# The value-path bias row added to x on GpSimd, with a chunk ring of three and a re-cut order of work

## The diff under test

- Row bias: the two matmuls with ones leave each V' tile. The bias row is kept on all 128 partitions (`brow_bc`), and GpSimd adds it to each x tile before VectorE uses that tile in the x2 sum.
- Ring of ternary output chunks: 3 buffers instead of 4.
- Inverse deviations of the first layernorm: by pairs of tiles.
- Last tile of y: stored by SyncE instead of GpSimd.
- `N_LN2A` goes from 5 to 6, and the written-out orders of all engines are re-cut; so the second layernorm of tile 6 now stands in front of the first group of gate and up, and ternary passes 32 to 47 stand later among the `silu` pieces.

```diff
-N_LN2A = 5
+N_LN2A = 6
...
-    f8o = [sbuf(big, f"f8o{i}", [128, 2048], F8) for i in range(2)] + f8x
+    f8o = [sbuf(big, "f8o0", [128, 2048], F8)] + f8x
+    brow_bc = sbuf(big, "brow_bc", [128, E], BF16)
...
             def rstd1(t):
-                e.wait_ge(v_bn, t + 1)
-                e.tensor_scalar(out=rstd[:, t:t + 1], in0=mv[:, t, 1:2], scalar1=EPS, scalar2=None,
-                                op0=ALU.add).then_inc(g_ve, 1)
+                n = t // 2 + 1
+                e.wait_ge(v_bn, t + 1)
+                e.tensor_scalar(out=rstd[:, t - 1:t + 1], in0=mv[:, t - 1:t + 1, 1], scalar1=EPS,
+                                scalar2=None, op0=ALU.add).then_inc(g_ve, 1)
...
+            def x_bias(t):
+                if t == 0:
+                    e.wait_ge(a_brow, 1)
+                e.wait_ge(d_xr[t % 2], 16 * (t // 2 + 1))
+                e.tensor_tensor(out=x2r[t % 2][:], in0=x2r[t % 2][:], in1=brow_bc[:], op=ALU.add
+                                ).then_inc(g_xb, 1)
...
@@ tensor: vprime(t)
                 for oh in range(2):
                     for ec in range(NE):
-                        e.matmul(ps[:, oh * 512:(oh + 1) * 512],
-                                 xn_fm[:, ec, t * 128:(t + 1) * 128],
-                                 Wp[:, ec, oh * 512:(oh + 1) * 512], start=(ec == 0), stop=False)
-                    mm = e.matmul(ps[:, oh * 512:(oh + 1) * 512], ones[0:1, :],
-                                  brow[0:1, oh * 512:(oh + 1) * 512], start=False, stop=True)
+                        mm = e.matmul(ps[:, oh * 512:(oh + 1) * 512],
+                                      xn_fm[:, ec, t * 128:(t + 1) * 128],
+                                      Wp[:, ec, oh * 512:(oh + 1) * 512],
+                                      start=(ec == 0), stop=(ec == NE - 1))
...
@@ scalar: bias_row, ternary_pass(i)
-                e.activation(out=brow[0:1, :], in_=psC0[0:1, :], func=AF.Copy, bias=0.0, scale=1.0
+                e.activation(out=brow_bc[:], in_=psC0[:], func=AF.Copy, bias=0.0, scale=1.0
...
-                if i >= 4:
-                    e.wait_ge(d_f8[i % 4], 16 * (i // 4))
+                if i >= 3:
+                    e.wait_ge(d_f8[i % 3], 16 * (i // 3))
...
@@ vector: x2_sum(t)
-                e.wait_ge(d_xr[t % 2], 16 * (t // 2 + 1))
+                e.wait_ge(g_xb, t + 1)
...
@@ sync: the end
+            for hf in range(2):
+                e.wait_ge(v_y, NT + hf)
+                e.dma_start(out=y_d[S - 128:S, 512 * hf:512 * hf + 512],
+                            in_=x2l[1][:, 512 * hf:512 * hf + 512]).then_inc(d_yl, 16)
+            e.wait_ge(d_yl, 16 * 2)
```

More of the change, by code:

```diff
@@ L72, with kt_uses @@
 PT_AFTER = {6: 0, 7: 1, 8: 4, 9: 5, 12: 8, 13: 9, 14: 10, 15: 11}
-N_LN2A = 5
+N_LN2A = 6
+N_KPE = 4
+def kt_uses(hh):
+    return sum(1 for j in range(2 * N_KPE, hh + 1) if j % 3 == hh % 3)
 def p_slot(t):
@@ L236, in _build @@
     d_xd = [sem(f"d_xd{i}") for i in range(3)]
-    d_f8 = [sem(f"d_f8{i}") for i in range(4)]
+    d_f8 = [sem(f"d_f8{i}") for i in range(3)]
     d_gt = [sem(f"d_gt{i}") for i in range(2)]
@@ L346, in dt_load @@
                     e.wait_ge(a_ps, N_PASS)
-                for j in range(4):
-                    e.wait_ge(d_f8[j], 16 * (9 if i == 0 else 12))
+                for j in range(3):
+                    e.wait_ge(d_f8[j], 16 * (12 if i == 0 else 16))
                 e.dma_start(out=dt8[i][:].rearrange("p (a x) -> p a x", a=4),
@@ L351, in dt_load @@
                             ).then_inc(d_dt[i], 16)
-            rstd1(0)
             rstd1(1)
+            rstd1(3)
             ln1_xn(1)
-            rstd1(2)
-            rstd1(3)
+            rstd1(5)
             ln1_xn(3)
-            for i in range(4, 10):
-                rstd1(i)
+            rstd1(7)
             ln1_xn(5)
+            rstd1(9)
             ln1_xn(7)
-            rstd1(10)
             wvo_load(0)
+            wvo_load(1)
             ln1_xn(9)
+            wvo_load(2)
             rstd1(11)
[L367 to L370, removed]
             wvo_load(3)
-            rstd1(14)
             wvo_load(4)
             ln1_xn(11)
+            for i in range(5, 8):
+                wvo_load(i)
+            rstd1(13)
+            stage_load(0)
+            stage_load(1)
+            ln1_xn(13)
+            stage_load(2)
             rstd1(15)
[L376 to L379, removed]
             ln1_xn(15)
-            for i in range(35):
+            for i in range(3, 23):
+                stage_load(i)
+            x_bias(0)
+            stage_load(23)
+            x_bias(1)
+            for i in range(24, 35):
                 stage_load(i)
@@ L463, in _ @@
             clip(25)
+            x_bias(12)
             ternary_store(25)
@@ L473, in _ @@
             ternary_store(28)
+            x_bias(13)
             stage_load(63)
             clip(29)
+            clip(30)
             ternary_store(29)
+            x_bias(14)
+            ternary_store(30)
             stage_load(64)
-            clip(30)
+            stage_load(65)
             clip(31)
-            ternary_store(30)
-            stage_load(65)
             ternary_store(31)
-            for i in range(66, 73):
+            for i in range(66, 69):
                 stage_load(i)
-            rstd_2(6)
-            stage_load(73)
+            x_bias(15)
+            stage_load(69)
+            stage_load(70)
+            rstd_2(7)
+            for i in range(71, 74):
+                stage_load(i)
+            for i in range(8, 11):
+                rstd_2(i)
             stage_load(74)
-            rstd_2(7)
-            rstd_2(8)
             stage_load(75)
+            rstd_2(11)
             stage_load(76)
-            rstd_2(9)
+            rstd_2(12)
             stage_load(77)
-            rstd_2(10)
-            rstd_2(11)
             stage_load(78)
-            rstd_2(12)
+            rstd_2(13)
             stage_load(79)
-            stage_load(80)
-            rstd_2(13)
-            stage_load(81)
             rstd_2(14)
-            stage_load(82)
             rstd_2(15)
-            clip(32)
-            clip(33)
+            for i in range(80, 83):
+                stage_load(i)
+            for i in range(32, 35):
+                clip(i)
             ternary_store(32)
             stage_load(83)
-            clip(34)
             ternary_store(33)
@@ L564, in _ @@
             x2_load(1)
[L565 to L570, removed]
+            for c in range(NT - 1):
+                e.wait_ge(v_y, c + 1)
+                e.dma_start(out=y_d[c * 128:(c + 1) * 128, :], in_=x2l[c % 2][:]
+                            ).then_inc(d_y[c % 2], 16)
                 if c + 2 < NT:
@@ L590, in x_load, with k_trans @@
                             ).then_inc(d_x[t % 6], 16)
[L592 to L595, removed]
+            def k_trans(g, cc, hf):
+                hh = 2 * (4 * g + cc) + hf
+                e.wait_ge(v_kq, hh + 1)
+                if g:
                     e.wait_ge(p_dn, 4 * (g - 1) + cc + 1)
-                    e.dma_start_transpose(out=k_fm[cc][:, 16 * hf:16 * hf + 16, :], in_=kq[hh % 3][:]
-                                          ).then_inc(d_kt[hh % 3], 16)
+                else:
+                    e.wait_ge(a_t, PST["r", 15, 0] + 1)
+                e.dma_start_transpose(out=k_fm[cc][:, 16 * hf:16 * hf + 16, :], in_=kq[hh % 3][:]
+                                      ).then_inc(d_kt[hh % 3], 16)
             def x2_store(t):
@@ L636, in gu_load @@
                 if n < 8:
-                    for j in range(4):
-                        e.wait_ge(d_f8[j], 16 * (n + 1))
+                    for j in range(3):
+                        e.wait_ge(d_f8[j], 16 * ((4 * n + 6 - j) // 3))
                 e.dma_start(out=gt[i][:].rearrange("p (a x) -> p a x", a=2),
@@ L669, in _ @@
             x2_store(7)
+            xr_load(9)
             xd_load(5)
             x2_store(8)
-            xr_load(9)
             xr_load(10)
             x2_store(9)
+            xd_load(6)
             xr_load(11)
             x2_store(10)
+            xr_load(12)
             x2_store(11)
-            xr_load(12)
+            x2_store(12)
             xr_load(13)
-            x2_store(12)
+            xr_load(14)
             gu_load(0)
             x2_store(13)
-            xr_load(14)
+            x2_store(14)
+            xr_load(15)
             gu_load(1)
-            xr_load(15)
-            x2_store(14)
             gu_load(2)
+            xd_load(7)
             x2_store(15)
-            xd_load(6)
             gu_load(3)
-            for i in range(7, 10):
+            for i in range(8, 11):
                 xd_load(i)
             gu_load(4)
-            xd_load(10)
             xd_load(11)
+            xd_load(12)
             gu_load(5)
[L697 to L702, removed]
+            for i in range(13, 16):
+                xd_load(i)
+            for i in range(6, 16):
                 gu_load(i)
```

(347 more changed lines are left out.)

322 lines of the change are left out of this document (145 added, 177 removed).

## The computation

```python
n = layernorm(x)
q, k, v = n @ Wq.T + bq, n @ Wk.T + bk, n @ Wv.T + bv
s = (q @ k.T) / sqrt(1024)               # 2048 x 2048, only the top 32 of each row kept
x = x + softmax(top32(s)) @ v @ Wo.T + bo
n = act_quant(layernorm(x))              # 8-bit steps, one scale per row
g = silu(n @ ternary(w_gate).T)          # weights rounded to -1, 0, 1 times their mean |w|
u = n @ ternary(w_up).T                  # inner size 4096
x = x + act_quant(g * u) @ ternary(w_down).T
```

## The kernel as it stood

| what | number |
|---|---|
| PE busy over the span | 1135.3 us (95%) |
| VectorE, ScalarE, GpSimd busy | 625.7, 569.9, 256.3 us |
| PE idle for x2 of the tile before (line 898) | 14.6 us in 5 waits |
| PE idle for a normalized tile made by GpSimd, by VectorE (line 770) | 6.0 us in 3 waits, 2.6 us in 1 |
| PE idle for the transfer of up weights (line 920) | 5.7 us in 2 waits |
| load of an x tile into x2r, store of x2 (median to landing) | 6.5 us, 5.9 us |
| busy from 210 to 278 us, V' and after: PE, VectorE | 68.00 and 18.57 us of 68.00 |
| VectorE, second layernorm of a tile: two statistics passes, rounding | 680 and 673, 875 ns |
| GpSimd's last issue of y | 0.55 us |

### Its profile

One profiled execution on the slowest core, in us unless ns is written; L12 is line 12 of the kernel. 1 busy time (PEld: TensorE's weight loads), 2 busy tenths in 40 slices (PEclk: granted clock), 3 DMA queues, 4 the chain that ended last, 5 costly groups with the idle time before them and its releaser, 6 DMA issues.

```text
span 1198.6 us, 16823 instructions; the slowest of 8 cores (1189.9 to 1198.6 us)
## 1 busy us (share of the span) xinstructions
PE 1135.3 (95%) x5832; PEld 526.5 (44%) x5832; DVE 625.7 (52%) x906; ACT 569.9 (48%) x561; POOL 256.3 (21%) x344
## 2 busy tenths in 40 slices
PE   5889999999999986998999899999999999999996
PEld 2544443345444443444445344444444444444442
DVE  3727999411599999458884244323335233443200
ACT  1446897844677866557999442502215012215000
POOL 0650111140555554112242441000000000000000
PEclk9789999999999998999999899999999999999998
DMA  9798667752988688879855876474212762214730
GB/s 279 234 198 258 208 215 245 249 173 105 292 275 303 237 294 287 287 272 313 282 179 151 298 265 218 110 164 113 71 71 57 161 170 71 71 36 94 157 101 35
DMA packets 104066, 227.62 MB, mean 190 GB/s; under 512 B 55856, under 2 KB 55856, under 8 KB 91696
## 3 DMA queue, kind: packets, MB, share of 16 engines
q0 software_dynamic: 25136, 138.47, 36.0%
q1 hardware_dynamic: 70688, 72.36, 21.5%
q10 hardware_dynamic: 8160, 15.73, 4.0%
HBM read 188.83 MB, written 29.36 MB: 182 GB/s over the span
## 4 chain that ended last, share of the span: by engine, by line
PE 73%; DVE 10%; issue 8%; DMA 5%; SPq 1%; POOL 1%; ACT 1%; DVEq 0%; POOLq 0%; ACTq 0%
PE psA L920 17%; PE psA L932 17%; PE psA L961 9%; PE psC L961 9%; PE psA L825 5%; PE psA L862 5%; PE psC L898 4%; DMA xs<-x 3%; PE psA L798 3%; PE psA L836 2%; DMA ut<-scr_tu 2%; DVE fh L1751 1%; DVE qinvx L1802 1%; PE psA L865 1%; PE psT L779 1%
## 5 line engine op out<-in xcount | busy, mean ns | idle before, releaser
L920 PE MATMUL psA<-gt,qx 128*128 128x512 fp8e4 x1024 | 244.9, 382 | 5.7 <-DMA ut<-scr_tu 5.7
L932 PE MATMUL psA<-ut,qx 128*128 128x512 fp8e4 x1024 | 242.6, 380 | 0.5 <-DVE h L1868 0.5
L1324 ACT ACTIVATE sg<-psA,sclg 128x512 f32<-128x512 f32 x128 | 87.7, 685 | 309.5 <-PE psA L920 309.1
L1868 DVE SCALAR_TENSOR_TENSOR h<-psA,sclu,sg 128x512 f32<-128x512 f32 x128 | 95.8, 750 | 224.7 <-PE psA L932 199.5
L920 PEld LDWEIGHTS psA<-gt,qx 128*128 128x128 bf16 x1024 | 100.1, 98 | 126.0 <-issue 10.3
L932 PEld LDWEIGHTS psA<-ut,qx 128*128 128x128 bf16 x1024 | 100.1, 98 | 121.6 <-issue 3.0
L825 PE MATMUL psA<-xn_fm,qx 128*128 128x512 bf16 x512 | 113.0, 379 | 2.8 <-ACT qx L1212 1.7
L961 PE MATMUL psC<-dt,k_fm 128*128 128x512 fp8e4 x512 | 111.2, 379 | 0.0
L961 PE MATMUL psA<-dt,k_fm 128*128 128x512 fp8e4 x512 | 111.2, 379 | 0.0
L333 POOL TENSOR_SCALAR stg<-stg,wm,wnm 128x2048 f32<-128x2048 f32 x48 | 101.2, 2112 | 38.1 <-DMA stg<-wd_r 12.3
L1238 ACT ACTIVATE stg<-stg 128x2048 f32<-128x2048 f32 x48 | 91.4, 1905 | 0.9 <-DMA stg<-wu_r 0.9
(11 more groups left out here) (153 smaller groups left out, 1263.0 us busy)
## 6 DMA issues: line engine op xcount, KB each, us to landing
stg<-wg_r POOLq DMA_DIRECT2D x32, 1024.0 KB, 7.9
stg<-wu_r POOLq DMA_DIRECT2D x32, 1024.0 KB, 7.4
stg<-wd_r POOLq DMA_DIRECT2D x32, 1024.0 KB, 8.8
gt<-scr_tg SPq DMA_DIRECT2D x17, 512.0 KB, 6.0
ut<-scr_tu SPq DMA_DIRECT2D x17, 512.0 KB, 9.7
xs<-x SPq DMA_DIRECT2D x16, 512.0 KB, 7.0
x2r<-x SPq DMA_DIRECT2D x16, 512.0 KB, 6.5
scr_x<-x2r SPq DMA_DIRECT2D x16, 512.0 KB, 5.9
```

The lines of the kernel that those rows point to most:

```text
L920: mm = e.matmul(psA[cc % 2][:, 0:512], qx[:, c, ic, :], gt[i][:, ic * 512:(ic + 1) * 512], start=(ic == 0), stop=(ic == NE - 1))
L932: mm = e.matmul(psA[cc % 2][:, 512:1024], qx[:, c, ic, :], ut[i][:, ic * 512:(ic + 1) * 512], start=(ic == 0), stop=(ic == NE - 1))
L1324: e.activation(out=sg[cc % 2][:], in_=psA[cc % 2][:, 0:512], func=AF.Silu, bias=0.0, scale=sclg[:, c:c + 1]).then_inc(a_sg, 1)
L1868: e.scalar_tensor_tensor(out=h[cc][:, oc * 512:(oc + 1) * 512], in0=psA[cc % 2][:, 512:1024], scalar=sclu[:, c:c + 1], in1=sg[cc % 2][:], ...
```

## Measured

Run time stayed within half a per cent, down by 0.32%.

| | median | runs | ratio to before |
|---|---|---|---|
| before | 1203.01 us | 22 | |
| after | 1199.55 us | 22 | 0.9968, 95% interval 0.9957 to 0.9979 |

The change takes off 0.32%, some 3.5 to 4 us. The ratio leaves out three slow executions, one before (1342.35 us) and two after (1316.31 and 1303.88 us); in those two the cores of one die had a lower granted clock.

What follows compares the result with a forecast made beforehand. The prediction took TensorE to bound V' and VectorE to set the pace from 326 to 485 us. Its sum was 1201.3 - 13.4 - 1 - 0.5 + 3 + 1 = 1190.4; it predicted 1190.5 us, between 1184 and 1200.

Steps and rivals of the forecast that it cites:

- the likeliest case: Whole kernel: the change makes it faster by over 0.5%, given a chance of 0.72.
- The step that failed: VectorE's stage: 16 GpSimd additions of 1.2 to 2.4 us, 19 to 38 us in all, fit into GpSimd's 76 us.
- The rival: VectorE's stage: additions queue in order on GpSimd, each x2 sum 1.2 us late, 19 us, 1210 us; slower had chance 0.08.
- The matmuls with ones: V' stage: each costs 0.42 us, 32 cost 13.4 us, which come off the path whole.
- The re-cut orders: VectorE's stage: the second layernorm of one more tile moves in, 3.4 us of passes, counted as 3 us more.
- the later ternary passes of the down weights: First down product: their later place may cost 1 us.
- The end: End of the kernel: storing over SyncE takes away part of a 0.55 us issue, counted as 0.5 us less.
- The start: Start of the kernel: pairs of inverse deviations shorten GpSimd's chain, where TensorE waited 6.0 us; counted as 1 us less.

## Review

### Why the prediction was wrong

1190.5 us was forecast and 1199.55 measured. The range, 1184 to 1200, held it; the likeliest case, faster by over 0.5%, did not come about.

**The main cause: GpSimd's idle time was taken as free.** The step that failed was that 16 additions of 1.2 to 2.4 us "fit into" 76 us in which GpSimd is idle. They are 2.13 us each, they fit, and VectorE hardly ever waits for their result. But in the stage that VectorE sets, from the top 32 of tile 8 to the mask of tile 15, some of VectorE's instructions stand still while GpSimd works: a masking pass of 0.75 us took 7.46 us beside an addition, an issue and two clips, an operation on 16 columns 1.66 us instead of 0.17. The stage grew from 170.8 to 196.5 us. With the additions cut to one column and all else as in the change it took 182.5 us, so they make 14.0 us of it, and the kernel took 1191.38 us, a ratio to the kernel before of 0.9890 against 0.9968, so they cost 9.4 us of the final time (the intervals leave some 5 to 14). Put alone into the old kernel, without the matmuls with ones, they brought it from a ratio of 0.9909 to 1.0015.

The traces place the loss inside VectorE's instructions. Summed over the stage, the time by which VectorE's instructions exceed the shortest of their form (by over 0.2 us each) is 8.2 us per core before, 26.3 after and 11.3 with the additions cut to one column. All of it lies in `tensor_tensor` and `tensor_scalar` passes that overlap an addition, a clip or an issue of GpSimd. The 80 max and replace passes of the stage take 97.0 us before and after.

The Trainium skill, SBUF — State Buffer, section "Who interferes with whom", says that VectorE and GpSimd share a pair of SBUF ports which one of them holds for a whole instruction, and that on VectorE the two-port modes of `tensor_scalar`, and operations with two SBUF inputs beside a GpSimd reader, are subject to it, while `tensor_reduce` is not. The trace agrees on which passes stretch: the masking `tensor_scalar` (778 to 1464 ns on average), but not the reduction (1213 and 1210 ns). By the page the engine that comes second waits until the other's instruction ends; here 7.46 us span four of GpSimd's, one after another, and the measurement decides.

The trace before already had it: no additions ran there, and the 8.2 us in that stage lie beside clips and issues. The rounding pass of the second layernorm, 0.69 us in the median, took up to 2.07 us, here beside a clip:

```profile
314.82 2.04 POOL L333 TENSOR_SCALAR stg<-stg,wm,wnm 128x2048 f32<-128x2048 f32 x1
315.35 2.07 DVE L1814 TENSOR_SCALAR xq<-cen 128x1024 bf16<-128x1024 f32 x1 [5.61 <-ACT cen L1302]
```

The forecast used the mean of that group, 875 ns, as its price, and gave no reason why it lay above the median.

**The rival had the place, not the mechanism.** The forecast's strongest way to a slower kernel was additions that sit in GpSimd's queue and make each x2 sum late, for 19 us. The additions did cost that stage 14.0 us, but not in this way: VectorE's idle time in it is 12.1 us with the additions and 12.3 with one column of them. The loss lies inside VectorE's instructions, not in front of them.

**The matmuls with ones: right.** 0.42 us each and 13.4 us in all were forecast, from 2.15 us for nine matmuls against 1.73 for eight. V' became 13.4 us shorter (68.9 to 55.5), and with the matmuls alone left out the kernel before took 1193.06 us, ratio 0.9909, 11 us less. In the change this gain was there in full; the stage behind it lost it again.

**The re-cut orders: too small.** For the second layernorm of one more tile in VectorE's stage 3 us were counted. Without the effect of the additions that stage is still 11.7 us longer than before (182.5 against 170.8). By VectorE's instructions in it, 4.7 us are that tile and one more x2 sum; 6.0 us are masking products (multiplications by the mask) that now stand beside a clip (8 of them 17.3 us instead of 11.3, the same standing still as above), less 3.2 us on the 16-column operation, which meets fewer; 3.4 us are idle time, and the rest, under 1 us, is spread over small instructions. The one x2 sum is repaid behind the stage, where it no longer stands. This split is read from the traces; no kernel was run with the old order and the rest of the change, so that it is argued and not shown by a run. For the later ternary passes of the down weights 1 us was counted; in the change TensorE waited 1.1 us in all for the transfers of these weights, and before it did not wait for them.

**The end: the largest miss in the other direction.** Of SyncE's store 0.5 us were counted, part of an issue. It gave 8.1 us behind the last matmul, since GpSimd's closing drain of 7.0 to 7.3 us starts only when the last store that it waits for has landed. With the store put back on GpSimd the kernel took 1208.67 us, ratio 1.0031, 7.6 us more. None of the rows behind the forecast shows what fills the last 9 us of the span.

**The start: about as counted, and not steady.** For the pairs 1 us was counted. V' began 2.1 us earlier in the profiled execution of the change, but at 191.3 us, the same as before, in that of the kernel with only the last store put back.

In final time: V' -13.4, the end -8.1, the additions +9.4, and +8.3 as the remainder that the re-cut orders and the start must hold, give -3.8 us (1203.01 x 0.0032). The time fell inside the forecast's range only because the end gave some 7.6 us that the forecast did not have; without them the change would have been slower than the kernel before, so that was luck.

### What to carry to other kernels

Work moved to an idle GpSimd is not free where VectorE sets the pace: here 34.1 us of additions lengthened such a stage by 14.0 us. To see the risk beforehand, look for VectorE passes whose longest instance is two or three times their median, and at what GpSimd does beside them. Look at what runs behind the last transfer, too; the engine that stores last should be one whose closing is short (here SyncE, not GpSimd; ScalarE's closing drain takes 14.0 us in these traces, beside other work). And when a gain moves a stage's start, check the stage by what it finishes in a stretch (207 against 189 instructions), not by how busy it is, since standing still looks like work.

### What the runs showed of the hardware that was not expected

- A VectorE pass can stand still through several GpSimd instructions in a row: 7.46 us beside an addition of 2.13 us, an issue of 0.56 us and two clips of 4.06 us together. Its record begins 0.18 us before the addition's, while GpSimd is still in another issue; whether that issue already held it is not shown.
- A matmul with one row in the contraction, between matmuls with 128 rows, cost 0.42 us of TensorE's time (by the forecast's rows, and again by what V' lost, 13.4 / 32), about twice the 0.216 us of the others, for the same 512 columns. Why is not shown.
- GpSimd's closing drain took 7.34 us before, 7.01 us after and 7.17 us with the store put back; SyncE's, which stood last after the change, took 0.013 us.
